# Constant rows of K by transfer, and the fourth maximum of a chunk ahead of the statistics

## What was changed

GpSimd no longer fills rows 32 to 63 of each half of the two K buffers. It fills a tile of 2 x 512 elements, and SyncE copies that tile by four transfers (two K buffers, two halves) over the two constant rows of each half. The first loads of K no longer wait for a fill; the first score matmul waits for the four transfers. In VectorE's order within a chunk, the turns of the fourth place now stand ahead of the statistics of the chunk two further on; the variance stays behind both.

```diff
--- before.py
+++ after.py
@@ -196,6 +196,8 @@
     A.stored = [ctx.enter_context(nc.semaphore(f"stored{s}")) for s in range(2)]
     A.STORES = 16 * 2 * 2 * KC
     A.LOADS = 8
+    A.k_rows = ctx.enter_context(nc.semaphore("k_rows"))
+    A.K_ROWS = 2 * 2 * 16
     return A
 
 
@@ -498,6 +500,7 @@
         rstd = [sb(f"rstd{s}", [P, TPC]) for s in range(2)]
         part = [[sb(f"part{s}{i}", [P, 2 * KC, CH], F16) for i in range(2)] for s in range(2)]
         wmax = sb("wmax_qk", [P, 2])
+        kconst = sb("kconst", [MPARTS, CH], F16)
         gmax = sb("gmax", [2, 1])
         gpow = sb("gpow", [2, 1])
         gdiag = sb("gdiag", [2, 2])
@@ -567,6 +570,13 @@
             for t, src, there in zip(w, (Wq, Wk, Wv), (w_in, w_in, wv_in)):
                 sp.dma_start(t[:], src.rearrange("(k p) n -> p k n", p=P)).then_inc(there, 16)
             load(1)
+            sp.wait_ge(fixed, 1)
+            for k in A.K:
+                for half in range(2):
+                    row = half * HALF + HROWS
+                    sp.dma_start(k[row:row + MPARTS, :, :].rearrange("p h (a n) -> p (h a) n", n=CH),
+                                 kconst[:].unsqueeze(1).to_broadcast([MPARTS, 2 * S // CH, CH])
+                                 ).then_inc(A.k_rows, 16)
             for n in range(NC):
                 b, c, s = n // NCH, n % NCH, n % 2
                 if n == 0:
@@ -585,22 +595,13 @@
                     sp.wait_ge(xn_ready, 2 * n + 4)
                     load(n + 3)
                 if n < NCH:
-                    if n == 0:
-                        sp.wait_ge(fixed, 2)
                     sp.wait_ge(stored[s], (n // 2 + 1) * STORES)
                     load_attention(sp, A, qk_d, 0, n)
                 elif n < 2 * NCH:
-                    if n == NCH:
-                        sp.wait_ge(fixed, 6)
                     load_attention(sp, A, qk_d, 1, 2 * NCH - 1 - n)
 
         @block.gpsimd
         def _(pool):
-            def constant_rows(k):
-                for half in range(2):
-                    rows = slice(half * HALF + 32, (half + 1) * HALF)
-                    nc.gpsimd.memset(k[rows, :, :], ONE).then_inc(fixed, 1)
-
             def normalise(n):
                 s = n % 2
                 pool.wait_ge(rstd_ready, n + 1)
@@ -623,21 +624,15 @@
                                             ALU.subtract).then_inc(xl_ready, 1)
 
             constants(nc, pool, identf, identb, identh, maskid, mask, eps, c_set, c_done)
+            nc.gpsimd.memset(kconst[:], ONE).then_inc(fixed, 1)
+            pool.wait_ge(fixed, 1)
             low_rows(0)
-            pool.wait_ge(xl_ready, 2)
-            constant_rows(A.K[0])
-            pool.wait_ge(fixed, 2)
             low_rows(1)
             nc.gpsimd.memset(A.V[:, :, H * VS:VW], 0.0).then_inc(fixed, 1)
             nc.gpsimd.memset(A.V[:, :, 0:H * VS].rearrange("p k (h e) -> p k h e", e=VS)[:, :, :, DH], 1.0
                              ).then_inc(fixed, 1)
-            pool.wait_ge(fixed, 4)
-            normalise(2)
-            low_rows(2)
-            pool.wait_ge(xl_ready, 6)
-            constant_rows(A.K[1])
-            pool.wait_ge(fixed, 6)
-            for n in range(3, NC):
+            pool.wait_ge(fixed, 3)
+            for n in range(2, NC):
                 normalise(n)
                 low_rows(n)
 
@@ -771,10 +766,9 @@
                 low_part(n, 3)
                 if n == 0:
                     scale_value_weight()
+                turns(n, 3)
                 if n + 2 < NC:
                     statistics(n + 2)
-                turns(n, 3)
-                if n + 2 < NC:
                     variance(n + 2)
                 turns(n, 4)
                 if n + 2 < NC:
@@ -1255,6 +1249,8 @@
                             max_turn_on_pe(nc, pe, n, PS, A, M, identh, maskid, mask)
                         turn, block = max(turn, back), max(block, blocks_until(it, 2 * k + pair))
                         if k == 0 and pair == 0:
+                            if it == 0:
+                                pe.wait_ge(A.k_rows, A.K_ROWS)
                             pe.wait_ge(mrows_in, (it + 1) * MROWS)
                         scores(it, k, pair)
                         if it + 1 == ITS:
```

## What the kernel has to compute

```python
x = x + attention(layernorm(x), Wq, Wk, Wv, Wo, bo)   # 16 heads of 16, causal softmax over 2048 keys
x = x + int8_linear(layernorm(x), Wf)                 # rows and columns scaled by their largest value / 127
```

## Baseline

| what | value |
|---|---|
| time, median of 3 (lowest to highest) | 1663.27 us (1662.19 to 1663.84) |
| profiled execution, own time / span | 1664.65 us / 1662.9 us |
| PE busy | 1561.6 us (94%) |
| VectorE (DVE) busy | 1530.5 us (92%) |
| ScalarE (ACT) busy | 1362.9 us (82%) |
| GpSimd (POOL) busy | 289.5 us (17%) |
| reductions of the turns (L354, pmax), 960 of them | 1100.8 us, 1215 ns each |
| fills of K (L602), 4 of them | 14.0 us, 3504 ns each |
| first score of the attention stage | 223.39 us |

### Profiler output for the unedited kernel

The page is one execution under the profiler, slowest core; times in us unless marked ns, Lnnn a source line. Parts: engine busy times, 40 slices in busy tenths (PEclk is TensorE's granted clock), DMA queues, the critical chain, the costliest instruction groups (busy, mean ns, idle before and its releaser), DMA issues.

```text
span 1662.9 us, 40676 instructions
## 1 busy us (share of the span) xinstructions
PE 1561.6 (94%) x16715; PEld 623.7 (38%) x16715; DVE 1530.5 (92%) x1839; ACT 1362.9 (82%) x2659; POOL 289.5 (17%) x397
## 2 busy tenths in 40 slices
PE   4999999999999999999999999999999999999965
PEld 2454433333333333333333333333333333344433
DVE  6888889999999999999999999999999999578976
ACT  3555569999999999999999999999999999877641
POOL 4534301211111111111120202020202020100120
PEclk8999999999999999999999999999999999999976
DMA  3454310101111121211111212221212141035531
GB/s 102 146 168 137 115 52 18 51 27 41 59 49 59 48 60 46 60 47 60 47 60 47 67 48 63 48 66 45 67 42 79 35 130 59 21 117 149 151 108 64
DMA packets 105613, 118.79 MB, mean 71 GB/s; under 512 B 20688, under 2 KB 87508, under 8 KB 105428
## 3 DMA queue, kind: packets, MB, share of 16 engines
q1 hardware_dynamic: 105428, 116.19, 23.7%
HBM read 66.81 MB, written 48.76 MB: 70 GB/s over the span
## 4 chain that ended last, share of the span: by engine, by line
DVE 55%; PE 28%; ACT 1%; issue 1%; DMA 0%; SPq 0%; POOL 0%; DVEq 0%; ACTq 0%
DVE pmax L354 47%; PE psum L1161 12%; PE psum L1142 6%; DVE pblk L354 4%; PE psum L1202 3%; PE psum L262 3%; PE psum L276 2%; PE psum L281 2%; DVE V L1463 1%; DVE V L1444 1%; ACT prob L1332 1%; DVE f_amax L1469 1%; DVE V L1451 1%; PE psum L1226 1%; PE psum L1215 0%
## 5 line engine op out<-in xcount | busy, mean ns | idle before, releaser
L1332 ACT ACTIVATE prob<-psum 128x512 f32<-128x512 f32 (+1 forms) x2304 | 1180.8, 575 | 137.6 <-PE psum L1142 114.2
L354 DVE TENSOR_REDUCE pmax<-psum 128x2 f32<-128x1024 f32 (+1 forms) x960 | 1100.8, 1215 | 12.7 <-PE psum L281 6.7
L1161 PE MATMUL psum<-prob,V 128*32 128x256 f32 x8704 | 676.1, 391 | 0.0
L1142 PE MATMUL psum<-Q,K 50*128 50x512 f16 (+3 forms) x2560 | 465.1, 350 | 3.9 <-ACT prob L1332 1.0
L1398 POOL TENSOR_SCALAR_AFFINE_SELECT prob<-prob 128x512 f32<-128x512 f32 x256 | 159.7, 636 | 1182.5 <-ACT prob L1332 1180.0
L262 PE MATMUL psum<-K,Q 48*128 48x512 f16 x1536 | 298.4, 384 | 19.7 <-DVE pmax L354 18.9
L1161 PEld LDWEIGHTS psum<-prob,V 128*32 128x32 f32 x8704 | 181.5, 108 | 294.2 <-issue 214.0
L1142 PEld LDWEIGHTS psum<-Q,K 50*128 50x128 f16 x2560 | 174.6, 94 | 251.9 <-ACT prob L1332 185.5
L262 PEld LDWEIGHTS psum<-K,Q 48*128 48x128 f16 x1536 | 74.2, 93 | 265.2 <-DVE pmax L354 219.2
L354 DVE TENSOR_REDUCE pblk<-psum 128x8 f32<-128x1024 f32 x128 | 151.8, 1218 | 5.9 <-PE psum L281 5.8
L281 PE MATMUL psum<-K,Q 48*128 48x512 f16 (+3 forms) x1024 | 128.5, 298 | 0.0
(11 more groups left out here) (122 smaller groups left out, 721.7 us busy)
## 6 DMA issues: line engine op xcount, KB each, us to landing
f_x<-in_L_attn_x SPq DMA_DIRECT2D x32, 512.0 KB, 4.9
unnormalised<-ust SPq DMA_DIRECT2D x64, 256.0 KB, 2.9
q_parts<-part SPq DMA_DIRECT2D x64, 128.0 KB
k_parts<-part SPq DMA_DIRECT2D x64, 128.0 KB
Q<-q_parts SPq DMA_DIRECT2D x128, 64.0 KB, 2.6
K<-k_parts SPq DMA_DIRECT2D x128, 64.0 KB, 2.1
out<-V SPq DMA_DIRECT2D x16, 512.0 KB, 3.3
f_rs<-inverse_sums SPq DMA_DIRECT2D x28, 256.0 KB
```

Of the source, the lines that this page charges most:

```text
L354: nc.vector.tensor_reduce(to, of, axis=AX.X, op=ALU.max).then_inc(M.mx_free, 1)
L1142: m = nc.tensor.matmul(PS[:, SB + i % RING, at:at + n], K[it % 2][rows, pair, kb * P:(kb + 1) * P], Q[it % 2][rows, pair, (c + 1) * CH - n ...
L1161: m = nc.tensor.matmul(PS[32 * h:32 * h + 32, UB, to:to + n], V[:, it // NG * NT + kb, col:col + 32], prob[(it * NSTEP + k) % PRING][:, h, ...
L1332: nc.scalar.activation(prob[g % PRING][:, h, 0:n], PS[:, SB + i % RING, 0:n], ACT.Exp, scale=by).then_inc(exp_done, 1)
```

## Measured

The edit saved 0.76% of the run time.

| | before | after |
|---|---|---|
| time, median | 1662.73 us (4 runs, 1661.73 to 1663.84) | 1651.32 us (4 runs, 1647.69 to 1652.50) |
| ratio | | 0.9924 (95% interval 0.9911 to 0.9936) |
| span of the profiled execution | 1662.9 us | 1650.7 us |
| PE, VectorE, ScalarE, GpSimd busy | 1561.6, 1530.5, 1362.9, 289.5 us | 1562.4, 1523.9, 1363.3, 275.4 us |
| first exponential of the attention stage | 223.92 us | 209.79 us |

What follows compares the result with a forecast made beforehand. The projection stage was taken as paced by VectorE at the start, later by TensorE with VectorE close behind. Gains of 5.6 + 1.8 + 8 = 15.4 us gave 1648 us, range 1643 to 1655 us.

Steps and rivals of the forecast that it cites:

- the sum: Projection stage: 5.6 us and 1.8 us from removed GpSimd fills plus 8 us from VectorE's new order, 15.4 us in all.
- the order in a chunk: Later projection chunks: reducing the fourth turn before the statistics ends TensorE's 0.79 us waits, 8 us in all.
- the waits of the last two chunks: End of projection stage: chunks without statistics, for which 1.5 to 2 us were subtracted from TensorE's removable waits.
- The fills: Projection start: without GpSimd's K fill, VectorE operations of 3.52 and 2.75 us shrink, gaining 3.3 + 2.3 = 5.6 us.
- the second fill: Early projection stage: it held a 3.27 us reciprocal, GpSimd's normalisation and ScalarE's casts; removing it gains 1.8 us.
- my two terms: Early projection stage: the gains forecast from removing GpSimd's two K fills, 5.6 us and 1.8 us.
- the strongest way to the other side: Projection stage: gains waited off at transfers, third chunk's load pushed back, time 1667 us; any slower outcome given 0.02.
- The attention stage: After the projection stage: bound by the same maxima as before, it should only shift, with no gain or loss.

## Looking back

### Why the prediction was right, and what it left out

Predicted were 15.4 us, a time of 1648 us (1643 to 1655 us); measured were 11.4 us, 1651.32 us. Direction and range held. What the change removes came to more than the sum said (16.8 us up to the attention stage once no row of x is late), and the sum left out what is given back: 2.65 us at a late row of x, 0.9 us in the attention stage and 1.0 us in the last phase. The two errors partly cancel, and that is luck: without the first the time would have been further from 1648 us. (A turn, in what follows, is two banks of scores that TensorE fills and VectorE reduces; the projection stage works through x in 16 chunks.)

**The main cause: the order in a chunk.** I argued that TensorE, in each chunk, stood 0.79 us ahead of its last turn, because VectorE took 1.40 us of statistics before it reduced the fourth turn, and that 8 us would go. That holds. With the order alone changed the kernel took 1653.38 us against 1662.98 us, ratio 0.9941 (0.9924 to 0.9958), the attention stage began 9.0 us earlier, and TensorE's waits for the turns from 58 to 188 us fell from 8.1 to 0.2 us. With the old order and the constant rows by transfer, rows of x issued early, 7.6 us of them stayed, so it is the order that removes them. This is the larger part of the measured gain. The 8 us were 1 us too few, in part because the sum had no term for 0.8 us of such waits that another form of the turn's reduction ended (pblk, 2 of 0.4 us); the waits of the last two chunks, put at 1.5 to 2 us, stayed at 2.0 us. VectorE did the same work; only the piece for which nobody was waiting moved behind the piece for which TensorE waited. The chain that counts here is a ring: TensorE may fill a pair of banks only when the turn two before it is reduced, so VectorE's order sets TensorE's pace even though both are over nine tenths busy.

**The fills.** I argued that two VectorE operations at the start, 3.52 and 2.75 us long, were held by GpSimd's fills of K and would shrink by 5.6 us together. They shrank to 0.22 and 0.49 us, and ScalarE's first cast of a float16 part of Q came 5.5 us earlier (20.56 against 26.04 us). With each fill cut into 16 pieces, GpSimd spent more time on them (9.45 against 7.06 us) and the two operations still shrank to 0.32 and 0.49 us: here a `TENSOR_SCALAR` of VectorE from SBUF to SBUF waits until the GpSimd instruction that is running has ended, be it as small as the 3.52 us one, which has 2 x 2 elements. Yet cutting the fills gained no time clear of noise (1661.74 against 1662.98 us, ratio 0.9994, 0.9984 to 1.0005): of 4.9 us gained at that first cast 2.4 us were left at the attention stage, since the longer fills kept GpSimd's own work waiting. Taking the fills out of its queue did gain time. In the kernel before, a `TENSOR_SCALAR` that reads PSUM (0.16 us) and a reciprocal (0.17 us) ran unhindered beside the same fill:

```profile
16.53 0.16 DVE L713 TENSOR_SCALAR wpow<-psum 128x2 f32<-128x2 f32 x1 [0.68 <-PE psum L884]
16.72 0.17 DVE L715 RECIPROCAL winv_qk<-wpow 128x2 f32<-128x2 f32 x1
```

The Trainium skill, page "SBUF — State Buffer", section "Who interferes with whom", says that VectorE in its two-port modes and GpSimd share a pair of ports, that whichever comes first has it for the whole instruction, and that `tensor_scalar` can enter these modes when its operands allow it; by that rule the trace agrees, with the held and the unheld operations above. For the second fill I counted 1.8 us, and named a reciprocal of 3.27 us as the held operation. The held one was the `TENSOR_SCALAR` of 3.35 us just ahead of it (48.96 us), of the same kind as the other two; the reciprocal only stood behind it. With the constant rows by transfer, the old order, and rows of x issued early, the attention stage began 7.7 us earlier than before and the time was 1656.80 against 1663.15 us: that is the worth of both fills, against the 7.4 us of my two terms. The two gains add up: 7.7 us and the 9.0 us of the order are 16.7 us, and both together, with early rows, gave 16.8 us.

**What the sum left out: late rows of x.** I named it as the strongest way to the other side, and gave it no term. SyncE issues the rows of x behind a chunk's stores, and in the first four chunks it also waits for these stores to land (9.8 us in three waits from 40 to 100 us) and then issues eight loads of Q and K. In the changed kernel its loads of x are issued at 43.72, 57.25, 71.07 and 83.91 us, 12.8 to 13.8 us apart, whereas the compute has become faster than that (statistics at 52.03, 64.20 and 76.47 us, 12.2 us apart). So the gained lead is used up by the load at 83.91 us, which SyncE issues behind the stores of the fifth chunk: VectorE waits 3.14 us for it, and TensorE stands 2.42 us behind it. From there on SyncE waits for no landing, its loads follow 9.7 to 11.7 us apart, and VectorE waits only 0.47 us more. With that load issued ahead of the stores, the attention stage began at 207.14 us in place of 209.79 us and the time was 1646.43 us, ratio 0.9903 (0.9885 to 0.9921). No run took out the wait for the landing, so how much of the delay is that wait and how much the stores is not shown. In the kernel before, the same early issue gained nothing (ratio 0.9999, 0.9989 to 1.0008). So it is the changed kernel's own gain that was given back, 2.65 us of it by the traces. With the constant rows by transfer and the old order the loss is larger: of 8.8 us gained by 50 us, 3.3 us were left at the attention stage and 2.6 us in the time (1660.38 us); the early rows brought that back to 7.7 us and 6.35 us. The difference is the order once more: with the statistics ahead of the fourth turn, a late row holds the turn as well. The delay against the kernel with early rows also lasts: with the old order it is 4.3 us at the statistics behind the late row (104.41 against 100.13 us) and 4.3 us at the last ones, whereas with the new order it is 3.6 us (90.34 against 86.72 us) and shrinks to 2.7 us (168.74 against 166.08 us).

With early rows the change is worth 16.8 us at the start of the attention stage (207.14 against 223.92 us); that is the number to hold against my sum of 15.4 us, which was 1.4 us too small.

**The attention stage.** I argued that it should only shift. Nearly: from the first exponential to the first row maximum of the last phase the changed kernel needs 1236.4 us against 1235.5 us. The first 20 us of that stretch, the changed kernel and then the kernel before (from:to, us, busy PE, PEld, DVE, ACT, POOL, granted clock, DMA share, GB/s):

```profile
209.80:229.80 20.00, 19.05 (x160) 6.22 (x163) 15.29 (x14) 15.88 (x31) 0.00 (x0) 0.74 0.09 28
```

```profile
223.90:243.90 20.00, 18.84 (x174) 6.76 (x175) 16.17 (x14) 16.75 (x32) 0.00 (x0) 0.83 0.10 28
```

The granted clock is 0.74 against 0.83: TensorE spends longer at the lower of its two levels (1.2 and not 2.4 GHz; a mean of 0.74 is 52% of the 20 us there, 0.83 is 34%), and VectorE gets 0.9 us less done. In both kernels the low level follows the gaps where TensorE hands over from the projection to the attention stage: it was busy for 3.31 us of 219 to 224 us before and for 3.08 us of 205 to 210 us after, at a granted clock of 1.00, and the next two stretches of 5 us were granted 0.85 and 0.50, and 0.68 and 0.50. The kernel with transfers, new order and early rows shows 0.74 too, and takes 1236.1 us for the same stretch of work; those with the order alone and with the transfers alone show 0.83 and take 1235.4 and 1235.3 us. So the longer low stretch goes with the 0.9 us; no run changed the clock alone. Why only the combination falls longer was not settled.

**The rest.** From the first row maximum of the last phase to the end, where all kernels have the same instructions, the profiled executions took 203.5 us before, 204.5 us after, and 201.9 to 204.4 us in the variants that only reorder or cut the work of the projection. The 201.9 us belong to the changed kernel with early rows. So 1 us of the difference between prediction and result, and 2.6 of the 5.6 us between the profiled executions of the changed kernel and of that with early rows, lie in this phase and not in what was edited; what makes it vary was not taken apart.

### What to carry to other kernels

Where two engines hand buffers to each other in a ring and both are nearly full, look in each period for the piece that the other engine waits for, and put the pieces that only a later period needs behind it. Keep long GpSimd fills away from VectorE's critical operations: a constant can come by a transfer, whereas a fill cut into pieces ended the hold here but still filled GpSimd's queue, and gained no time. When a stage gets faster, go through the in-order queue that feeds it: here one load that stood behind stores gave back 2.65 us, and 4.3 us when the transfers were changed alone.

### What the runs showed of the hardware that was not expected

- The hold of VectorE by a GpSimd fill lasts for one instruction and not for a run of them: beside 32 fills back to back (9.45 us), VectorE's operations of the held kind took 0.32 and 0.49 us, while one fill of 3.5 us held a 2 x 2 operation for 3.52 us.
- Cutting the fills into 16 made them longer, 9.45 and 8.26 us in place of 7.06 us for each pair: one piece took 302 to 588 ns, and a sixteenth of a whole fill is 219 ns.
- Two kernels whose projection stage was shorter by 14 to 17 us got a granted clock of 0.74 in the first 20 us of the attention stage. All the others, whose stage was between 9.0 us shorter and 0.5 us longer, got 0.83.
